# Depthwise outputs stored row by row inside their 8x8 blocks, with their scale moved to GpSimd, in an 8-core convolution and linear-attention kernel

## The chip, the cores and the metric

One Trainium2 chip, all 8 cores. Each core works on two of the sixteen images with its own copy of the weights, and the cores exchange nothing. The metric is the device time in microseconds of the slowest core. Five engines run side by side on a core: TensorE (PE in the rows; its weight loads are PEld), VectorE (DVE), ScalarE (ACT), GpSimd (POOL) and SyncE (SP), which only issues DMAs here. They wait for each other through semaphores.

## The reference

Two residual stages on x of shape (16, 64, 56, 56), both after a group norm. The first stage holds the change:

```
rep = silu(bn(conv3x3(x)) + bn(conv1x1(x)))
y   = rep + conv(x, dw7, groups=64) + conv(x, dwk, groups=64)   # two 7x7 depthwise
x   = x + silu(bn(y))
```

The second stage is linear attention over the 3,136 pixels of an image (elu+1 features, a layer norm, two hidden layers, a layer norm, a residual). It begins with a group norm over all pixels of the first stage's result, so nothing of it starts before the first stage has ended.

## The kernel before

A core holds its two images as 128 partitions (2 images x 64 channels) by 3,136 pixels. An image is cut into 7 strips of 8 rows (`NCH = 7`, 448 columns a strip, `cols(t)`), and each strip into 7 blocks of 8x8 pixels (`NB = 7`, `BLK = 8`).

**Depthwise path.** The two 7x7 filters are added, divided by their largest weight (`dw_scale`, one number a channel) and laid out as a table in DRAM, from which bands of taps come back (`bands`, in the tile `arena`). The normed image is transposed into windows (`t_hi`, `t_lo`, a high and a low half in fp16). For each channel TensorE then multiplies the windows (stationary, 128 columns) with the taps (moving, 128 columns: 64 pixels of a block, each with a high and a low half side by side, `h = 2`). Four matmuls a channel, 256 in all (L1128), fill 16 PSUM banks (`NBK = 16`, 4 channels a bank). In `bands` one pixel column of a block is a run of 8 pixels (16 fp16, 32 bytes); the next column begins `PITCH = 15` pixels, 60 bytes, further on. L1125 and L1127 walk the taps column by column, and a column along its run.

A bank is evicted by ScalarE (the low halves into `y_low`, L569) and VectorE (high plus low into `y_sb`, a view of `y_all`, L877, semaphore `yev_done`). After every fourth bank SP writes 16 channels to `y_dram` (L353), and reads them back as pixels of a strip (`back`, L348): partition = channel, and in a strip's 448 columns block after block, each with its 64 pixels in reverse and column by column. VectorE waits for all of them (`y_in`).

**Convolution path.** Seven strips of 3x3 convolution (36 matmuls each, L1111); two run ahead of the depthwise matmuls, five after them. ScalarE applies Silu to each (`convolved`, L546). As `yb` holds its pixels column by column, L546 writes `rep` in that order too: following elements of one instruction lie 8 floats, 32 bytes, apart (`block_order`).

**The end of the stage**, strip by strip: VectorE adds `dw_scale * yb` to `rep` (`add_depthwise`, L892, both read along memory), ScalarE takes Silu of it back into rows of pixels (`leave`, L578, which reads `rep` in 32-byte steps), GpSimd adds it to `xbuf` (L445, strips 0 to 5; VectorE the last one, L908), VectorE takes statistics (L761). ScalarE's order is written out by hand: leave 0 to 2, convolved 5, leave 3 to 5, convolved 6, leave 6. After the last statistics come the group norm and the attention.

**The start**: VectorE builds the table in nine steps (`tab_step`), then norms weights; TensorE sums squares of the weights by small matmuls with a matrix of ones (L1078 to L1081), and ScalarE reads the results out (`weight_norms`, L514 to L520) before it starts on the image (`pad`, L535, `high`, L541), on which VectorE's first `low` (L817) waits.

Of the kernel before, what the change touches and what calls it, by code (L numbers as in the profile page):

```python
# [87 lines left out]
def conv_and_linear_attention(nc, x, taps, conv_in, att_in, out):  # L88
# [6 lines left out]
    with ctx:  # L95
# [36 lines left out]
        dw_scale = sb("dw_scale", [P, 1])  # L132
        h_bias = sb("h_bias", [2 * C, 1])
# [40 lines left out]
        def cutter(room):  # L174
# [47 lines left out]
            sem(n) for n in ("set_step", "set_log", "set_ps", "set_sig", "conv_ready", "weights"))  # L222
        st_done, aggr_done, gm_ps, gd_done, gl_done, rstd_done = (
# [7 lines left out]
        y_in = sem("y_in")  # L231
# [28 lines left out]
        def block_order(tile, t):  # L260

            return tile[:, cols(t)].rearrange("p (k f) -> p k f", k=NB)[:, :, ::-1].rearrange("p k (c r) -> p r k c", r=BLK)
# [46 lines left out]
        def _(sp):  # L309
# [40 lines left out]
            for g in range(C // YG):  # L350
                cs = slice(g * YG, (g + 1) * YG)
                sp.wait_ge(yev_done, (g + 1) * YG // BKC)
                sp.dma_start(y_dram[:, cs, :], y_sb[:, cs, :]).then_inc(y_out[g], 16)  # L353
                if g >= 1:
                    back(g - 1)
# [79 lines left out]


# [50 lines left out]
        def _(act):  # L487
# [22 lines left out]
            def weight_norms():  # L510

                act.wait_ge(set_ps, 1)
                act.wait_ge(early, 4)
                nc.scalar.activation(h_bias[:, :], bank[5][:, 448:449], ACT.Copy).then_inc(set_sig, 1)  # L514
                nc.scalar.activation(conv_s[:, :], bank[5][:, 449:450], ACT.Ln, scale=NORM_DIV, bias=floor[:, 0:1]).then_inc(set_sig, 1)
                nc.scalar.activation(sig[:, :], bank[5][:, 450:454], ACT.Ln, scale=NORM_DIV, bias=floor[:, 0:1]).then_inc(set_sig, 1)
                nc.scalar.activation(sig_row[:, :], bank[6][:, 448:448 + C], ACT.Ln, scale=NORM_DIV, bias=floor[:, 0:1]).then_inc(set_sig, 1)
                act.wait_ge(set_sig, 4)
                for tile, power in ((sig_row, -0.5), (conv_s, -0.5), (sig, 0.5)):
                    nc.scalar.activation(tile[:, :], tile[:, :], ACT.Exp, scale=power).then_inc(set_sig, 1)  # L520
# [22 lines left out]
            def convolved(t):  # L543
                act.wait_ge(biased, 1)
                act.wait_ge(conv_ps, t + 1)
                nc.scalar.activation(block_order(rep, t), bank[6 + t % 2][:, 0:CH].rearrange("p (r k c) -> p r k c", r=ROWS, k=NB),  # L546
                                     ACT.Silu, scale=conv_s[:, 0:1],
# [28 lines left out]
            def leave(t):  # L576
                act.wait_ge(y_done, t + 1)
                nc.scalar.activation(yb[:, cols(t)].rearrange("p (r k c) -> p r k c", r=ROWS, k=NB), block_order(rep, t), ACT.Silu,  # L578
                                     scale=rsq[:, 2 * C + 2:2 * C + 3], bias=t3[:, 0:1]).then_inc(z_done, 1)
# [142 lines left out]
        def _(dve):  # L722
# [26 lines left out]
            assert steps["tab_step"] == TAB_STEPS  # L749

# [138 lines left out]
            def add_depthwise(t):  # L889
                dve.wait_ge(rep_done, t + 1)  # L890
                rv = rep[:, cols(t)]
                nc.vector.scalar_tensor_tensor(rv, yb[:, cols(t)], dw_scale[:, 0:1], rv, ALU.mult, ALU.add).then_inc(y_done, 1)  # L892
# [158 lines left out]
        def _(pe):  # L1051
# [28 lines left out]
            nc.tensor.matmul(bank[5][:, 450:454], ones[:, :], sq_l[:, :], start=True, stop=True)  # L1080
            nc.tensor.matmul(bank[5][:, 448:449], w1m_raw[0:C, :], V["ln1_b"][0:C], start=True, stop=True).then_inc(set_ps, 1)  # L1081
# [34 lines left out]
            def depthwise(k):  # L1116
# [3 lines left out]
                for c in range(k * BKC, (k + 1) * BKC):  # L1120
# [3 lines left out]
                    dst = bank[k % 4][:, (c % BKC) * n:(c % BKC + 1) * n].rearrange("p (c r h) -> p c r h", c=BLK, h=2)  # L1124
                    for s in range(2):  # L1125
                        taps = bands[:, c, s * ROWS:s * ROWS + BLK * PITCH, :].rearrange("p (c r) h -> p c r h", r=PITCH)[:, :, 0:BLK, :]
# [220 lines left out]
```

## Time and profile before

| what | us |
|---|---|
| median of 3 runs | 182.02 (181.04 to 183.76) |
| the profiled execution | 181.93 |
| its span on the slowest core, 3 (the others 174.5 to 179.3) | 179.9 |
| outside the span | 2.0 |

| engine | busy us | share of the span |
|---|---|---|
| TensorE matmul | 131.0 | 73% |
| TensorE weight load | 82.4 | 46% |
| VectorE | 129.6 | 72% |
| ScalarE | 96.9 | 54% |
| GpSimd | 73.2 | 41% |

The kernel goes through stages with different limits, so these shares tell little by themselves. The chain of work that ended last, followed back from the end of the span, says which engine or transfer held each stretch; the timeline and the busy times of a stretch say what lay beside it. Starts are in us from the start of the span. PEclk is TensorE's granted clock: 1.00 is 2.4 GHz, 0.50 is 1.2 GHz.

### The profile page before, as it was taken

Reading aid. Unit: us, or ns where it says so; the run is one execution under the profiler, and the core shown is the slowest. Engines: PE = TensorE matmul, PEld = TensorE weight load, DVE = VectorE, ACT = ScalarE, POOL = GpSimd, SP = SyncE. Lnnn points to the kernel's source line nnn. Section 1 sums busy time; section 2 is a strip of 40 time slices with the busy share of each in tenths; the row PEclk is TensorE's granted clock in tenths of the full one; section 3 lists DMA queues with packets and bytes.
Section 4 is the critical chain, followed back from the end, with each engine's and each line's share of the span. In section 5 each row is a group of like instructions: output and inputs, shape, how many; then the busy total and the mean of one; then the engine's idle time right before and its main releaser. Section 6 shows DMA issues by size and latency. Waiting matters only on the chain.

```text
span 179.9 us, 3113 instructions; the slowest of 8 cores (174.5 to 179.9 us)
## 1 busy us (share of the span) xinstructions
PE 131.0 (73%) x1123; PEld 82.4 (46%) x1123; DVE 129.6 (72%) x258; ACT 96.9 (54%) x187; POOL 73.2 (41%) x96
## 2 busy tenths in 40 slices
PE   0940587279199999999920798587795699989861
PEld 0730586136158998555710675355331334333320
DVE  0699899999993445100595549996879959999972
ACT  2121188521624443231788389893596279867761
POOL 8940069998500000000483059700677457505210
PEclk9997557957969999999995589999999789999999
DMA  4953899993000259978000000000000000011131
GB/s 119 234 205 81 156 174 178 181 170 53 16 12 4 90 138 165 164 107 62 0 0 0 0 4 0 0 5 0 4 0 0 0 2 21 1 47 58 58 117 58
DMA packets 17614, 12.08 MB, mean 67 GB/s; under 512 B 7288, under 2 KB 16056, under 8 KB 17600
## 3 DMA queue, kind: packets, MB, share of 16 engines
q1 hardware_dynamic: 17312, 11.06, 32.3%
q10 hardware_dynamic: 288, 0.83, 1.6%
q8 instruction: 9, 0.15, 0.4%
q14 instruction: 5, 0.04, 0.1%
HBM read 7.76 MB, written 3.30 MB: 61 GB/s over the span
## 4 chain that ended last, share of the span: by engine, by line
DVE 43%; PE 27%; DMA 11%; issue 9%; ACT 7%; POOL 1%; SPq 0%; DVEq 0%; ACTq 0%
PE bank L1128 8%; DVE moving L811 5%; DMA y_dram<-y_all 5%; DMA yb<-y_dram 4%; DVE bn L761 3%; DVE t_lo L817 3%; DMA taps_raw<-taps 3%; PE bank L1069 3%; DVE win_f L807 3%; PE bank L1111 3%; PE bank L1257 3%; DVE y_all L933 2%; DVE rep L892 2%; DVE xs_lo L1001 2%; DVE tab L746 2%
## 5 line engine op out<-in xcount | busy, mean ns | idle before, releaser
L1111 PE MATMUL bank<-pad,conv_w 128*64 128x448 f16 x252 | 28.5, 391 | 1.2 <-DMA pad<-moving 1.2
L1069 PE MATMUL bank<-ones 128*128 128x256 f16 x122 | 19.4, 327 | 4.9 <-POOL pair_off L389 4.3
L1111 PEld LDWEIGHTS bank<-pad,conv_w 128*64 128x64 f16 x252 | 15.6, 120 | 13.5 <-issue 5.3
L1069 PEld LDWEIGHTS bank<-ones 128*128 128x128 f16 x122 | 14.0, 118 | 8.8 <-POOL pair_off L389 4.3
L464 POOL TENSOR_TENSOR y_all<-y_all,arena 128x512 f32<-128x512 f32 (+3 forms) x8 | 8.2, 1024 | 20.8 <-ACT arena L628 20.8
L892 DVE SCALAR_TENSOR_TENSOR rep<-yb,dw_scale,rep 128x448 f32<-128x448 f32 x7 | 5.8, 854 | 14.2 <-DMA yb<-y_dram 13.5
L1095 PE MATMUL bank<-ident,win_f 128*112 128x128 f32 x56 | 9.9, 337 | 7.9 <-DVE win_f L807 4.3
L445 POOL TENSOR_TENSOR xbuf<-xbuf,yb 128x448 f32<-128x448 f32 x6 | 7.3, 1227 | 18.7 <-ACT yb L578 18.5
L546 ACT ACTIVATE rep<-bank,conv_b,conv_s 128x448 f32<-128x448 f32 x7 | 8.3, 1189 | 11.9 <-PE bank L1111 11.9
L541 ACT ACTIVATE t_hi<-bank 112x512 f16<-112x512 f32 x14 | 8.0, 597 | 12.3 <-PE bank L1095 12.2
L1128 PE MATMUL bank<-arena,t_hi 112*128 112x128 f16 x128 | 14.4, 218 | 0.0
L1128 PE MATMUL bank<-arena,t_lo 112*128 112x128 f16 x128 | 14.4, 217 | 0.0
L470 POOL TENSOR_TENSOR win_f<-arena,win_f 64x512 f16<-64x512 f32 (+3 forms) x8 | 8.6, 1078 | 12.8 <-DVE win_f L990 12.8
L877 DVE TENSOR_TENSOR y_all<-bank,y_low 98x256 f32<-98x256 f32 x16 | 6.8, 425 | 9.5 <-ACT y_low L569 9.5
L1061 PE MATMUL bank<-mv,pair_mean 128*128 128x2 f32 x4 | 1.2, 363 | 16.6 <-DVE mv L765 16.6
L1095 PEld LDWEIGHTS bank<-ident,win_f 128*112 128x112 f32 x56 | 8.3, 169 | 9.4 <-DVE win_f L807 4.8
L1128 PEld LDWEIGHTS bank<-arena,t_hi 112*128 112x128 f16 x128 | 12.3, 96 | 0.4 <-issue 0.4
L1128 PEld LDWEIGHTS bank<-arena,t_lo 112*128 112x128 f16 x128 | 12.3, 96 | 0.0
L578 ACT ACTIVATE yb<-rep,t,rsq 128x448 f32<-128x448 f32 x7 | 8.3, 1211 | 6.2 <-DVE rep L892 6.2
L431 POOL TENSOR_TENSOR moving<-win_f,pad 64x448 f16<-64x448 f32 x7 | 10.0, 1435 | 3.5 <-ACT pad L535 2.1
L1257 PE MATMUL bank<-win_f,w2c 128*64 128x512 f32 (+3 forms) x16 | 6.8, 509 | 5.6 <-DVE win_f L1008 3.3
L431 POOL TENSOR_TENSOR pad<-win_f,moving 64x448 f16<-64x448 f32 x7 | 10.2, 1461 | 0.5
(205 smaller groups left out, 351.0 us busy)
## 6 DMA issues: line engine op xcount, KB each, us to landing
arena<-table SPq DMA_DIRECT2D x16, 224.0 KB
y_dram<-y_all SPq DMA_DIRECT2D x4, 392.0 KB
yb<-y_dram SPq DMA_DIRECT2D x8, 196.0 KB, 6.6
xbuf<-x SPq DMA_DIRECT2D x3, 448.0 KB, 9.6
out<-xbuf SPq DMA_DIRECT2D x4, 256.0 KB, 2.0
pad<-moving SPq DMA_DIRECT2D x14, 58.0 KB, 4.5
conv_raw<-conv_in ACTq DMA_DIRECT2D x1, 456.0 KB, 5.6
att_raw<-att_in ACTq DMA_DIRECT2D x1, 352.0 KB, 9.1
```

Of the source, the lines that this page charges most:

```text
L431: nc.gpsimd.tensor_tensor(by_halves(inside(low[h], t)), in_bands(t, h), by_halves(inside(high[h], t)), ALU.subtract).then_inc(pad_done, 1)
L464: nc.gpsimd.tensor_tensor(q_all[:, span(n)], q_all[:, span(n)], rz[n % 2][:, 0:SIZES[n]], ALU.mult).then_inc(qz_done, 1)
L470: nc.gpsimd.tensor_tensor(x1_lo[n % 2][h, 0:w], mn[n % 2][h, 0:w], x1_hi[n % 2][h, 0:w], ALU.subtract).then_inc(ml1_done, 1)
L546: nc.scalar.activation(block_order(rep, t), bank[6 + t % 2][:, 0:CH].rearrange("p (r k c) -> p r k c", r=ROWS, k=NB), ACT.Silu, scale=conv ...
L578: nc.scalar.activation(yb[:, cols(t)].rearrange("p (r k c) -> p r k c", r=ROWS, k=NB), block_order(rep, t), ACT.Silu, scale=rsq[:, 2 * C + ...
L811: nc.vector.tensor_scalar(inside(moving[h], t), rows_of(xbuf[h, cols(t)]), x_stat[h, 3:4], x_stat[h, 4:5], ALU.mult, ALU.add).then_inc(pt1 ...
L892: nc.vector.scalar_tensor_tensor(rv, yb[:, cols(t)], dw_scale[:, 0:1], rv, ALU.mult, ALU.add).then_inc(y_done, 1)
L1069: nc.tensor.matmul(bank[5][:, 0:2 * P], idle[:, 0:P], idle, start=True, stop=True)
L1095: mm = nc.tensor.transpose(bank[g % 4][0:KIN, k * P:(k + 1) * P], window(g * TGRP + k), ident[:, :])
L1111: mm = nc.tensor.matmul(bank[6 + t % 2][h, 0:CH], conv_w[:, half, 3 * a + b, :], pads[img][:, t * ROWS + a:(t + 1) * ROWS + a, b:b + W], s ...
L1128: mm = nc.tensor.matmul(dst, tile[:, c, s * STRIP:s * STRIP + M], taps, start=(s == 0 and half == 0), stop=(s == 1 and half == 1))
L1257: nc.tensor.matmul(dst[0:C, 0:w], w2c[:, :], h0[:, 0:w], start=True, stop=True)
```

## The change

The pixels of a block leave TensorE row by row instead of column by column: `taps` and `dst` are rearranged so that the matmul goes through the 8 columns at one row before it goes to the next row. The two halves of a pixel (4 bytes) are still side by side; the next pixel of the moving operand is then 60 bytes away, in all 64 steps. The result is written to PSUM in running order, as before.

Both Silu instructions now read and write along memory: `rep` is kept in rows of pixels. VectorE's addition reads `yb` in the order of rows (runs of 8 floats, backward), as a plain tensor_tensor without the scale. The scale is applied by GpSimd, in place, to each evicted bank of `y_sb` (16 new instructions, 98x256), and SP's writes wait for it (`ysc_done` for `yev_done`). As the channel runs along the free axis there, the scale is needed as a row: VectorE puts `dw_scale` on a diagonal (`dw_diag`), a matmul with ones turns it into a row in all partitions, ScalarE copies it out (`dw_row`).

```diff
         def block_order(tile, t):
-            return tile[:, cols(t)].rearrange("p (k f) -> p k f", k=NB)[:, :, ::-1].rearrange("p k (c r) -> p r k c", r=BLK)
+            return tile[:, cols(t)].rearrange("p (k f) -> p k f", k=NB)[:, :, ::-1].rearrange("p k (r c) -> p r k c", r=BLK)
...
-                sp.wait_ge(yev_done, (g + 1) * YG // BKC)
+                sp.wait_ge(ysc_done, (g + 1) * YG // BKC)
...
             pool.wait_ge(pad_done, IMGS * NCH)
+            pool.wait_ge(row_done, 1)
+            for k in range(NBK):
+                pool.wait_ge(yev_done, k + 1)
+                ys = y_sb[:, k * BKC:(k + 1) * BKC, :]
+                nc.gpsimd.tensor_tensor(ys, ys, dw_row[0:NQ, k * BKC:(k + 1) * BKC].unsqueeze(2).broadcast_to([NQ, BKC, BLK * BLK]),
+                                        ALU.mult).then_inc(ysc_done, 1)
...
                 nc.scalar.activation(h_bias[:, :], bank[5][:, 448:449], ACT.Copy).then_inc(set_sig, 1)
+                nc.scalar.activation(dw_row[:, :], bank[5][:, 256:256 + C], ACT.Copy).then_inc(row_done, 1)
...
-                nc.scalar.activation(block_order(rep, t), bank[6 + t % 2][:, 0:CH].rearrange("p (r k c) -> p r k c", r=ROWS, k=NB),
-                                     ACT.Silu, scale=conv_s[:, 0:1],
+                nc.scalar.activation(rep[:, cols(t)], bank[6 + t % 2][:, 0:CH], ACT.Silu, scale=conv_s[:, 0:1],
                                      bias=conv_b[:, 0:1]).then_inc(rep_done, 1)
...
-                nc.scalar.activation(yb[:, cols(t)].rearrange("p (r k c) -> p r k c", r=ROWS, k=NB), block_order(rep, t), ACT.Silu,
-                                     scale=rsq[:, 2 * C + 2:2 * C + 3], bias=t3[:, 0:1]).then_inc(z_done, 1)
+                nc.scalar.activation(yb[:, cols(t)], rep[:, cols(t)], ACT.Silu, scale=rsq[:, 2 * C + 2:2 * C + 3], bias=t3[:, 0:1]).then_inc(z_done, 1)
...
+            dve.wait_ge(masks, 9)
+            step(nc.vector.tensor_scalar(dw_diag[:, :], ident[0:C, 0:C], dw_scale[0:C, 0:1], None, ALU.mult))
...
-                rv = rep[:, cols(t)]
-                nc.vector.scalar_tensor_tensor(rv, yb[:, cols(t)], dw_scale[:, 0:1], rv, ALU.mult, ALU.add).then_inc(y_done, 1)
+                rv = rep[:, cols(t)].rearrange("p (r k c) -> p r k c", r=ROWS, k=NB)
+                nc.vector.tensor_tensor(rv, rv, block_order(yb, t), ALU.add).then_inc(y_done, 1)
...
+            nc.tensor.matmul(bank[5][:, 256:256 + C], ones[0:C, :], dw_diag[:, :], start=True, stop=True)
             nc.tensor.matmul(bank[5][:, 448:449], w1m_raw[0:C, :], V["ln1_b"][0:C], start=True, stop=True).then_inc(set_ps, 1)
...
-                    dst = bank[k % 4][:, (c % BKC) * n:(c % BKC + 1) * n].rearrange("p (c r h) -> p c r h", c=BLK, h=2)
+                    dst = bank[k % 4][:, (c % BKC) * n:(c % BKC + 1) * n].rearrange("p (r c h) -> p r c h", c=BLK, h=2)
...
-                        taps = bands[:, c, s * ROWS:s * ROWS + BLK * PITCH, :].rearrange("p (c r) h -> p c r h", r=PITCH)[:, :, 0:BLK, :]
+                        taps = bands[:, c, s * ROWS:s * ROWS + BLK * PITCH, :].rearrange("p (c r) h -> p r c h", r=PITCH)[:, 0:BLK, :, :]
```

GpSimd's queue between the last piece of the convolution's low half (`pad<-win_f,moving`) and the residual additions, before:

```order
L431 TENSOR_TENSOR moving<-win_f,pad 64x8x56
L431 TENSOR_TENSOR pad<-win_f,moving 64x8x56
L440 MEMSET arena 128x4x2 x6
L445 TENSOR_TENSOR xbuf<-xbuf,yb 128x448 x6
L459 TENSOR_TENSOR xs_lo<-xs_f,xs_hi 128x512
```

and of the change:

```order
L434 TENSOR_TENSOR moving<-win_f,pad 64x8x56
L434 TENSOR_TENSOR pad<-win_f,moving 64x8x56
L443 TENSOR_TENSOR y_all<-y_all,dw_row 98x256 x16
L449 MEMSET arena 128x4x2 x6
L454 TENSOR_TENSOR xbuf<-xbuf,yb 128x448 x6
```

The sixteen scalings stand where GpSimd had only waited for the depthwise matmuls; the six memsets for the attention stand behind them.

TensorE's queue at the start, around the small matmuls that sum the squares of the weights, before:

```order
L1062 MATMUL bank<-mv,pair_off 128x1
L1078 MATMUL bank<-ones,sq_c 64x1 x2
L1079 MATMUL bank<-sq_c,ones 128x64
L1080 MATMUL bank<-sq_l,ones 128x4
L1081 MATMUL bank<-conv_raw,att_raw 128x1
L1069 MATMUL bank<-ones 128x256 x2
L1095 MATMUL bank<-ident,win_f 112x128 x12
```

and of the change:

```order
L1072 MATMUL bank<-mv,pair_off 128x1
L1088 MATMUL bank<-ones,sq_c 64x1 x2
L1089 MATMUL bank<-sq_c,ones 128x64
L1090 MATMUL bank<-sq_l,ones 128x4
L1091 MATMUL bank<-dw_diag,ones 128x64
L1092 MATMUL bank<-conv_raw,att_raw 128x1
L1079 MATMUL bank<-ones 128x256 x2
L1106 MATMUL bank<-ident,win_f 112x128 x12
```

One matmul of 64 columns has come in ahead of the one that releases ScalarE, and with it the first transposes of the image have moved back. The 256 depthwise matmuls keep their place and their number.

## Rows read from the trace of the kernel before

**Rows 1.** Chain that ended last, 48 to 108 us: start, us, what.
```profile
55.55 14.43 PE bank L1128 x256
...
70.86 8.13 DMA y_dram<-y_all
...
79.36 6.60 DMA yb<-y_dram
...
85.98 0.70 DVE rep L892
...
86.70 1.25 ACT yb L578
...
88.02 1.14 POOL xbuf L445
...
95.05 1.16 ACT rep L546
...
96.24 0.69 DVE rep L892
...
96.96 1.22 ACT yb L578
...
98.87 0.64 DVE bn L761
...
100.94 5.00 PE bank L1069 x30
```

**Rows 2.** Timeline of SP's DMA issues: start, us, engine, line, transfer, count.
```profile
63.71 0.32 SPq L353 DMA_DIRECT2D y_dram<-y_all  x1
...
68.02 1.41 SPq L348 DMA_DIRECT2D yb<-y_dram  x2
```

**Rows 3.** Busy time by stretch: us, engines' busy us, PEclk, DMA share, GB/s.
```profile
70.90:74.50 3.60, 3.60 (x40) 2.09 (x38) 1.40 (x6) 0.87 (x1) 0.00 (x0) 1.00 1.19 171
74.50:79.00 4.50, 4.50 (x50) 2.62 (x48) 0.00 (x0) 1.54 (x2) 0.00 (x0) 1.00 0.97 163
...
95.00:99.60 4.60, 0.00 (x0) 0.00 (x0) 3.10 (x6) 3.70 (x4) 1.13 (x1) 0.50 0.00 0
```

**Rows 4.** Timeline of TensorE, the five convolution strips behind the depthwise matmuls.
```profile
69.89 17.43 PE L1111 MATMUL bank<-pad,conv_w 128*64 128x448 f16 x180
```

**Rows 5.** ScalarE by line and form: shapes, count, busy us, mean ns, idle before.
```profile
L546 ACT ACTIVATE rep<-bank,conv_b,conv_s 128x448 f32<-128x448 f32 x7 | 8.3, 1189 | 11.9 <-PE bank L1111 11.9
L578 ACT ACTIVATE yb<-rep,t,rsq 128x448 f32<-128x448 f32 x7 | 8.3, 1211 | 6.2 <-DVE rep L892 6.2
...
L535 ACT ACTIVATE pad<-xbuf,x_stat 64x448 f16<-64x448 f32 x7 | 5.2, 748 | 0.0
```

**Rows 6.** The same view for VectorE and GpSimd.
```profile
L807 DVE TENSOR_SCALAR win_f<-xbuf,x_stat 128x448 f32<-128x448 f32 x7 | 5.1, 726 | 0.1
L464 POOL TENSOR_TENSOR y_all<-y_all,arena 128x512 f32<-128x512 f32 x4 | 5.1, 1263 | 3.6 <-ACT arena L628 3.6
...
L464 POOL TENSOR_TENSOR y_all<-y_all,arena 128x192 f32<-128x192 f32 x2 | 1.3, 642 | 15.9 <-ACT arena L628 15.9
...
L867 DVE TENSOR_SCALAR att_raw<-att_raw,inv 128x64 f32<-128x64 f32 x3 | 0.8, 252 | 0.1
...
L908 DVE TENSOR_TENSOR xbuf<-xbuf,yb 128x448 f32<-128x448 f32 x1 | 0.6, 626 | 0.7 <-ACT yb L578 0.7
```

**Rows 7.** Timelines of TensorE, ScalarE and VectorE from 21 to 26 us.
```profile
21.16 0.69 PE L1079 MATMUL bank<-sq_c,ones 64*128 64x64 f32 x2
21.78 0.59 PE L1080 MATMUL bank<-sq_l,ones 128*128 128x4 f32 x2
...
23.27 0.32 ACT L517 ACTIVATE sig_row<-bank,floor 128x64 f32<-128x64 f32 x1
...
24.95 0.60 ACT L541 ACTIVATE t_hi<-bank 112x512 f16<-112x512 f32 x1 [0.22 <-PE bank L1095]
...
25.66 0.69 DVE L817 TENSOR_TENSOR t_lo<-bank,t_hi 112x512 f16<-112x512 f32 x1
```

More of the change, by code:

```diff
@@ L132, in conv_and_linear_attention @@
         dw_scale = sb("dw_scale", [P, 1])
+        dw_diag = sb("dw_diag", [C, C])
+        dw_row = sb("dw_row", [P, C])
         h_bias = sb("h_bias", [2 * C, 1])
@@ L222, in conv_and_linear_attention @@
             sem(n) for n in ("set_step", "set_log", "set_ps", "set_sig", "conv_ready", "weights"))
+        row_done = sem("row_done")
         st_done, aggr_done, gm_ps, gd_done, gl_done, rstd_done = (
@@ L230, in conv_and_linear_attention @@
         y_out = [sem(f"y_out{g}") for g in range(C // YG)]
-        y_in = sem("y_in")
+        y_in, ysc_done = sem("y_in"), sem("ysc_done")
         conv_ps, rep_done, y_done, z_done, x1_done = (
```

## The prediction

> **What bounds the kernel now.** I read the chain that ended last first, cut to the stage that the change touches, then the timelines beside it. The chain runs [rows 1]: 256 depthwise matmuls, 14.43 us, 56.4 ns each; eviction of the last bank, done at 70.85; the last write to DRAM, 8.13; the last read back, 6.60, landing at 85.96; then VectorE's first addition and the strip-by-strip end of the stage, until the last statistics end at 99.51. The reader should see three pieces. From 55.5 to 70.9 TensorE bounds: it has no gap. From 70.9 to 86.0 the transfers bound, and they are late because the DMA engines are full (share about 1 [rows 3]) with the earlier groups: from the last eviction to the last landing it takes 85.96 - 70.85 = 15.1 us. How long would it take with less of a backlog? The second write was issued at 63.71, and its read-back, which waits for it, at 68.02, 4.3 us later [rows 2]; with 0.4 for issue and 6.6 for the last read that is 11.3. So 3.8 us of the 15.1 are backlog. TensorE's five convolution strips [rows 4] end at 87.3, long before they are needed. From 86.0 to 99.5 additions, Silu, residual additions and statistics hand over to each other: 13.5 us.
>
> **The change, part by part.** The profiled execution took 181.93 (span 179.9 and 2.0 around it), next to the median of 182.02, so the sum is made on 181.93.
>
> *The start.* VectorE's `dw_diag` is one more 64-column tensor_scalar in a queue without gaps; such a one took 252 ns [rows 6], so 0.3 with its step. TensorE's new matmul has the shape of L1079, whose successor started 0.62 later [rows 7]; ScalarE's copy of 64 columns costs about 0.2 (L517's whole duration is 0.32). Together the first `high` (24.95) starts about 0.8 later. VectorE's first `low` starts at 25.66, 0.11 after that `high` ended, so of the 0.8 about 0.1 is covered by VectorE's own work and about 0.7 becomes a wait, on top of the 0.3. At least 0.3 and at most 1.0; VectorE has other work on either side that can take some of it back: I take 0.8.
>
> *The depthwise matmuls.* They keep their number and their columns; what changes is how the moving operand lies in memory. Before, 16 fp16 stood in a row; now each pair of 4 bytes stands alone, 60 bytes from the next. The trace has no TensorE instruction that reads so. Bounds: below, nothing, as TensorE skips from row to row of 56 pixels in L1111 without an idle stretch [rows 4], and VectorE's L807, which writes in 32-byte steps, took 726 ns where L908 took 626 for as many elements along memory [rows 6]. From above, ScalarE: its two Silu instructions step 32 bytes an element, L546 on the writing and L578 on the reading side, and take 1,189 and 1,211 ns, where L535, also 448 elements with scale and bias from tiles, takes 748 along memory [rows 5]. That is 441 to 463 ns over 448 elements, 0.98 to 1.03 ns for each access that stands alone. TensorE today goes through a pair in 56.4 / 64 = 0.88 ns, about ScalarE's pace of an element, so I take ScalarE's row as the nearer one: 64 pairs x 0.98 = 63 ns a matmul, 119 instead of 56, and 256 x 63 ns = +16.1 us. Were it paid by each of the 128 columns, it would be +32.
>
> What that does behind it: the banks would come every 1.9 us instead of 0.9, the DMA engines would no longer be full, and the 3.8 us of backlog would go: 16.1 - 3.8 = 12.3 reach the stage's end. The five convolution strips start later as well (17.43 us), but they end some 17 us after the last depthwise matmul, while the last one is needed only some 21 after it: about 13 for eviction, scaling and transfers, and eight more until ScalarE has reached strip 6.
>
> *GpSimd's scaling.* Between 192 columns at 642 ns and 512 at 1,263 (L464, the same operation) a bank of 256 comes to 0.77 [rows 6]. Fifteen of sixteen lie beside TensorE's next banks; the last stands between the last eviction and the last write: +0.8 with its semaphore. The memsets behind it are for the attention, 20 us later.
>
> *Silu and the addition.* Along memory I take 750 ns (L535) for 1,189 and 1,211: 0.45 less each, 14 times. Five of the seven convolved strips are done before 86 and hide behind transfers. Of the nine from 86.0 on, three stand bare on the chain [rows 1]: the first leave (86.70), the last convolved (95.05) and the last leave (96.96): 1.35. Between them GpSimd's six residual additions at 1.14 or more follow each other and VectorE's additions and statistics share the time, so only part of the six others counts: replaying this stretch with 750 ns I come from 13.5 to 11.5, so -2.0. At least 0 (if Silu itself is slow), at most 9 x 0.45 = 4.0. VectorE's addition becomes a tensor_tensor (626 ns along memory, L908 [rows 6]; L892's two bare ones were 0.69 and 0.70 [rows 1]); its `yb` now runs backward in runs of 8 floats, which no row shows. Below, no difference; above, 0.98 ns for each of 448 elements, 0.4 an instruction. I take none, by the nearer L908.
>
> Sum: +0.8 +16.1 -3.8 +0.8 -2.0 = +11.9, 193.8 us.
>
> **Rivals.**
>
> *TensorE reads the pairs at full pace.* Then the sum is 0.8 + 0.8 - 2.0 = -0.4: 181.5, no slower. For it: a pair is still 4 adjacent bytes, and L807's steps cost little. Against it: both of ScalarE's rows. It decides below about 30 ns more a matmul: there 256 x 30 ns = 7.7, less 3.8 of backlog and 0.4, is the 3.6 us that are 2%. The Trainium skill (Advanced Engine Details and Errata, SBUF Cachelines) has a rule that speaks for it: full performance as long as at least two accesses fall on one 16-byte line, and the two halves of a pixel are two such accesses. By that rule the time would be this rival's, 181.5; ScalarE's steps of 32 bytes, one access a line, agree with the rule's other side.
>
> *GpSimd becomes the bound.* If TensorE keeps its pace, a bank comes every 0.90 us and a scaling takes 0.77. If VectorE's work beside it stretched it to L464's 1.26, sixteen would fall 16 x 0.36 = 5.8 behind: 187.3. It decides from 0.90 on. Against it: in that stretch VectorE has nothing but the evictions to do.
>
> *Silu itself is slow*, not its steps: then the -2.0 falls away, 195.8 or, with TensorE at pace, 183.5. For it: 1,189 and 1,211 are nearly equal though one writes and the other reads in steps. The Trainium skill (ScalarE: Activation LUTs, Step-by-step) says that ScalarE's rate doesn't depend on the function; no row here shows Silu along memory.
>
> *Everything is gained.* TensorE at pace, all nine Silu savings on the chain (-4.0), the start at 0.3, GpSimd 0.8, and TensorE's clock, which falls to 0.50 while it waits for the statistics [rows 3], falls later, so that part of the 30 matmuls behind them (5.00 us [rows 1]) runs at 2.4 GHz: 1.2 at most. -4.1: 177.8.
>
> **How the numbers follow.** TensorE clearly slowed 0.53; pairs at full pace 0.37, with or without Silu's gain; GpSimd the bound 0.04; everything gained 0.06. What a measurement of this kernel can tell from no change is about 2%, 3.6 us. The likeliest case gives 193.8; its own range is 186 to 197, from 87 ns a matmul to 130. Beyond it lie 160 ns and more (about 0.1). The whole range has to reach over the full-pace case down to 179, and leaves out about 0.07 below and 0.1 above. Faster 0.06, the same 0.37, slower 0.53 + 0.04 = 0.57.
>
> **What would show each step.** The depthwise matmuls' stretch in the chain (14.43 now, about 30 then, TensorE still without a gap), the spacing of ScalarE's evictions (0.9 or 1.9), the time from the last eviction to the last landing (15.1 now, about 12.1 with the scaling then), the Silu rows' mean (750 or 1,200), the scaling's mean (0.77), VectorE's first `low` (25.66 now, about 26.6 then), and the time from the first addition to the last statistics (13.5 or 11.5). The prediction is wrong if a depthwise matmul stays near 56 ns; everything else here is worth 2 us or less.

## The result and the profile after

The changed kernel takes 195.19 us (median of 5 runs, 194.37 to 195.66), the kernel before on the same chip 183.29 (5 runs, 181.04 to 183.91): a ratio of 1.0837 with a 95% interval of 1.0659 to 1.1014. The ratios and intervals, here and below, are those on record for executions in the faster of the chip's two states, while the medians count all executions (195.19 / 183.29 = 1.065). On the 182.02 us that the prediction started from this is 182.02 x 1.0837 = 197.3, 3.5 above the forecast of 193.8 and just above the 197 at which its range ends. The sign and the main cause are as forecast; two terms of the sum were mis-sized by about 2 us each, in opposite directions, and one of them, the start, missed its own bounds.

The chain of the changed kernel that ended last (core 7, span 193.4), in the same form as [rows 1]:

```profile
58.37 28.45 PE bank L1139 x256
...
87.76 0.62 POOL y_all L443
...
88.40 4.07 DMA y_dram<-y_all
...
92.83 7.15 DMA yb<-y_dram
...
100.01 0.64 DVE rep L902
...
101.51 6.75 POOL xbuf L454 x5
...
111.30 0.64 DVE bn L771
...
113.37 5.68 PE bank L1079 x30
```

The 256 depthwise matmuls start 2.82 us later (55.55 before) and take twice as long, 111.1 ns each for 56.4. TensorE's granted clock is 1.00 from 60 to 86 us, so it is not the clock that halves the pace. The last write takes 4.07 for 8.13: the DMA share while it runs is 0.73, where it was about 1 before [rows 3]. From 101.51 on GpSimd's residual additions follow each other for 6.75 us, so that they, and no Silu, set the pace at the end of the stage.

The rows by line and form (busy us, mean ns, then idle time before them), which answer to [rows 5] and [rows 6]:

```profile
L443 POOL TENSOR_TENSOR y_all<-y_all,dw_row 98x256 f32<-98x256 f32 x16 | 9.8, 612 | 28.9 <-DVE y_all L887 28.9
L902 DVE TENSOR_TENSOR rep<-rep,yb 128x448 f32<-128x448 f32 x7 | 5.7, 843 | 10.3 <-DMA yb<-y_dram 10.3
L556 ACT ACTIVATE rep<-bank,conv_b,conv_s 128x448 f32<-128x448 f32 x7 | 5.0, 718 | 13.6 <-PE bank L1122 13.6
L587 ACT ACTIVATE yb<-rep,t,rsq 128x448 f32<-128x448 f32 x7 | 5.1, 756 | 6.2 <-DVE rep L902 6.2
```

Silu along memory takes 718 and 756 ns, as the 750 taken from [rows 5]. VectorE's addition has the mean that it had before (854). GpSimd's scaling takes 612 ns and waits 28.9 us in all.

From the one chain to the other the profiled span goes from 179.9 to 193.4, and this is where the 13.5 us come from:

| piece | before | after | measured | predicted |
|---|---|---|---|---|
| first depthwise matmul on the chain | 55.55 | 58.37 | +2.8 | +0.8 |
| the 256 matmuls | 14.43 | 28.45 | +14.0 | +16.1 |
| their end to the last write's issue | 69.98 to 70.86 | 86.82 to 88.40 | +0.7 | +0.8 |
| that issue to the first addition | 15.12 | 11.61 | -3.5 | -3.8 |
| first addition to the end of the last statistics | 13.53 | 11.93 | -1.6 | -2.0 |
| from there to the end | 80.39 | 81.46 | +1.1 | 0 |
| sum | | | +13.5 | +11.9 |

The +1.1 in the last piece is no part of the change: in both kernels some cores need about 80.2 us there and others about 81.3, and the slowest core of before happened to be one of the first sort.

### The profile page after: what moved, and what is told of

Read it like the earlier page. It is cut to its first block, busy times and chain, and to the rows that moved or that the text cites. A ratio compares the mean times of both kernels' runs of the same rounds, so it can differ in the third digit from the quotient of the medians.

```text
span 193.4 us, 3136 instructions; the slowest of 8 cores (183.3 to 193.4 us)
## 1 busy us (share of the span) xinstructions
PE 148.3 (77%) x1125; PEld 98.3 (51%) x1125; DVE 129.5 (67%) x259; ACT 90.9 (47%) x188; POOL 83.2 (43%) x112
## 4 chain that ended last, share of the span: by engine, by line
PE 37%; DVE 35%; DMA 8%; issue 7%; ACT 6%; POOL 4%; SPq 0%; DVEq 0%; ACTq 0%
PE bank L1139 15%; DMA yb<-y_dram 4%; POOL xbuf L454 3%; PE bank L1079 3%; DVE moving L821 3%; DVE t_lo L827 3%; PE bank L1122 3%; PE bank L1268 3%; DVE bn L771 3%; DMA taps_raw<-taps 2%; DMA y_dram<-y_all 2%; DVE xs_lo L1011 2%; DVE tab L754 2%; DVE win_f L817 2%; PE bank L1244 2%
## 5 line engine op out<-in xcount | busy, mean ns | idle before, releaser
L1122 PE MATMUL bank<-pad,conv_w 128*64 128x448 f16 x252 | 29.0, 397 | 0.6 <-DMA pad<-moving 0.6
L1139 PE MATMUL bank<-arena,t_lo 112*128 112x128 f16 x128 | 28.4, 288 | 0.0
L1139 PE MATMUL bank<-arena,t_hi 112*128 112x128 f16 x128 | 28.4, 288 | 0.0
L1079 PE MATMUL bank<-ones 128*128 128x256 f16 x122 | 20.2, 336 | 5.0 <-POOL pair_off L392 4.3
L443 POOL TENSOR_TENSOR y_all<-y_all,dw_row 98x256 f32<-98x256 f32 x16 | 9.8, 612 | 28.9 <-DVE y_all L887 28.9
L1079 PEld LDWEIGHTS bank<-ones 128*128 128x128 f16 x122 | 14.4, 122 | 9.3 <-POOL pair_off L392 4.3
L578 ACT ACTIVATE y_low<-bank 98x256 f32<-98x256 f32 x16 | 6.1, 383 | 21.9 <-PE bank L1139 21.9
L1139 PEld LDWEIGHTS bank<-arena,t_hi 112*128 112x128 f16 x128 | 14.5, 113 | 0.4 <-issue 0.4
L1139 PEld LDWEIGHTS bank<-arena,t_lo 112*128 112x128 f16 x128 | 14.5, 113 | 0.0
L902 DVE TENSOR_TENSOR rep<-rep,yb 128x448 f32<-128x448 f32 x7 | 5.7, 843 | 10.3 <-DMA yb<-y_dram 10.3
L556 ACT ACTIVATE rep<-bank,conv_b,conv_s 128x448 f32<-128x448 f32 x7 | 5.0, 718 | 13.6 <-PE bank L1122 13.6
```

Of the source, the lines that this page charges most:

```text
L443: nc.gpsimd.tensor_tensor(ys, ys, dw_row[0:NQ, k * BKC:(k + 1) * BKC].unsqueeze(2).broadcast_to([NQ, BKC, BLK * BLK]), ALU.mult).then_inc( ...
L1079: nc.tensor.matmul(bank[5][:, 0:2 * P], idle[:, 0:P], idle, start=True, stop=True)
L1122: mm = nc.tensor.matmul(bank[6 + t % 2][h, 0:CH], conv_w[:, half, 3 * a + b, :], pads[img][:, t * ROWS + a:(t + 1) * ROWS + a, b:b + W], s ...
L1139: mm = nc.tensor.matmul(dst, tile[:, c, s * STRIP:s * STRIP + M], taps, start=(s == 0 and half == 0), stop=(s == 1 and half == 1))
```

## Experiments on the depthwise walk

The forecast cause of the doubled stage is that TensorE's moving operand comes in lone pairs of 4 bytes, 60 bytes apart. Against it stands what lies behind TensorE, GpSimd's scaling above all; and if it is the jumps, they might cost as much on the writing side. Four kernels take the change apart.

**Columns again.** The changed kernel, with TensorE's old walk and VectorE reading `yb` in steps instead:

```diff
-return tile[:, cols(t)].rearrange("p (k f) -> p k f", k=NB)[:, :, ::-1].rearrange("p k (r c) -> p r k c", r=BLK)
+return tile[:, cols(t)].rearrange("p (k f) -> p k f", k=NB)[:, :, ::-1].rearrange("p k (c r) -> p r k c", r=BLK)
...
-        dst = bank[k % 4][:, (c % BKC) * n:(c % BKC + 1) * n].rearrange("p (r c h) -> p r c h", c=BLK, h=2)
+        dst = bank[k % 4][:, (c % BKC) * n:(c % BKC + 1) * n].rearrange("p (c r h) -> p c r h", c=BLK, h=2)
...
-            taps = bands[:, c, s * ROWS:s * ROWS + BLK * PITCH, :].rearrange("p (c r) h -> p r c h", r=PITCH)[:, 0:BLK, :, :]
+            taps = bands[:, c, s * ROWS:s * ROWS + BLK * PITCH, :].rearrange("p (c r) h -> p c r h", r=PITCH)[:, :, 0:BLK, :]
```

> The changed kernel with TensorE's walk put back: taps and result column by column, as before; GpSimd's scaling and both Silu along memory stay, VectorE's addition now reads yb in 32-byte steps. Theory A (the lone 4-byte pairs of the moving operand double the matmul): 256 matmuls back to about 14.4 us (56 ns), time 181 to 185, as the start's cost and GpSimd's last scaling stay and the end of the stage is shorter by about 1.6. Rival B (the matmuls wait for something else that is new, such as GpSimd or the new row): they stay near 28.4 us and the time near 195. VectorE's addition: 626 to 850 ns if its steps cost nothing, up to 0.4 us more if they cost what ScalarE's did.

185.79 us, ratio 1.0252 (1.016 to 1.0343). By line and form (of the matmuls the half with `t_hi`; the half with `t_lo` is alike, here and below):

```profile
L1139 PE MATMUL bank<-arena,t_hi 112*128 112x128 f16 x128 | 14.4, 218 | 0.0
...
L902 DVE TENSOR_TENSOR rep<-rep,yb 128x448 f32<-128x448 f32 x7 | 8.4, 1219 | 12.7 <-DMA yb<-y_dram 12.7
```

The two halves alternate and their matmuls overlap, so a group's busy time is the length of the stage: 14.4 us, full pace, with GpSimd's scaling still in (612 ns here too). So GpSimd was not the bound in the changed kernel. The steps of 32 bytes that ScalarE got rid of now cost VectorE 1219 - 843 = 376 ns an addition, 0.84 ns an element, and the piece from the first addition to the statistics grows to 14.55 us; the whole kernel lies 0.8 above the range expected.

**The order alone.** The kernel before with only the row walk and the block order that goes with it; `dw_scale`, Silu's operands and the start stay:

```diff
-return tile[:, cols(t)].rearrange("p (k f) -> p k f", k=NB)[:, :, ::-1].rearrange("p k (c r) -> p r k c", r=BLK)
+return tile[:, cols(t)].rearrange("p (k f) -> p k f", k=NB)[:, :, ::-1].rearrange("p k (r c) -> p r k c", r=BLK)
...
-        dst = bank[k % 4][:, (c % BKC) * n:(c % BKC + 1) * n].rearrange("p (c r h) -> p c r h", c=BLK, h=2)
+        dst = bank[k % 4][:, (c % BKC) * n:(c % BKC + 1) * n].rearrange("p (r c h) -> p r c h", c=BLK, h=2)
...
-            taps = bands[:, c, s * ROWS:s * ROWS + BLK * PITCH, :].rearrange("p (c r) h -> p c r h", r=PITCH)[:, :, 0:BLK, :]
+            taps = bands[:, c, s * ROWS:s * ROWS + BLK * PITCH, :].rearrange("p (c r) h -> p r c h", r=PITCH)[:, 0:BLK, :, :]
```

> The kernel before with TensorE's walk alone changed to rows (and block_order to match); no scaling by GpSimd, no new row at the start; Silu reads and writes runs of 8 floats backward. Theory A: 256 matmuls 28.4 us, Silu 720 to 760 ns, and about 191 to 192.5, that is the changed kernel less what its start (2 to 3 us) and GpSimd's last scaling (0.7) cost. Rival C (the start's later beginning of the depthwise matmuls in the changed kernel's profile was chance or clock, not the new row): 194 to 195. Rival B: matmuls at 56 ns, about 181.

193.53 us, ratio 1.0695 (1.0553 to 1.0837). By line and form:

```profile
L1128 PE MATMUL bank<-arena,t_hi 112*128 112x128 f16 x128 | 28.4, 288 | 0.0
...
L578 ACT ACTIVATE yb<-rep,t,rsq 128x448 f32<-128x448 f32 x7 | 5.1, 756 | 7.4 <-DVE rep L892 7.4
L546 ACT ACTIVATE rep<-bank,conv_b,conv_s 128x448 f32<-128x448 f32 x7 | 5.0, 718 | 13.8 <-PE bank L1111 13.8
```

The walk alone doubles the stage. The time is above the 191 to 192.5 expected: without the new row at the start the slowest core (1) still begins its depthwise matmuls at 57.27 us, which the experiments on the start explain. And Silu, which here still reads or writes through the block order, only now in runs of 8 floats that go backward, has its 718 and 756 ns: it was the single steps of 32 bytes that made it slow, not the function and not the order.

**PSUM takes the rows.** TensorE reads along the runs, as before, and only its output is placed in row order, each pair of 8 bytes 64 bytes from the next. Once as an edit of the changed kernel (shown), and once of the kernel before, with the same line for `dst`, the new block order and nothing else of the change:

```diff
-        dst = bank[k % 4][:, (c % BKC) * n:(c % BKC + 1) * n].rearrange("p (r c h) -> p r c h", c=BLK, h=2)
+        dst = bank[k % 4][:, (c % BKC) * n:(c % BKC + 1) * n].rearrange("p (r c h) -> p c r h", c=BLK, h=2)
...
-            taps = bands[:, c, s * ROWS:s * ROWS + BLK * PITCH, :].rearrange("p (c r) h -> p r c h", r=PITCH)[:, 0:BLK, :, :]
+            taps = bands[:, c, s * ROWS:s * ROWS + BLK * PITCH, :].rearrange("p (c r) h -> p c r h", r=PITCH)[:, :, 0:BLK, :]
```

> The changed kernel, but TensorE reads the taps along their runs as before and puts the rows in order on the writing side: pairs of 8 bytes in PSUM, 64 bytes apart. Everything else of the change stays. Theory A with writes free: matmuls 56 ns, 181 to 184. Theory D (a lone pair costs on the writing side too): 111 ns or more, 195 or more.

> The kernel before with only the writing side of the matmul changed (pairs of 8 bytes in PSUM in the order of rows) and block_order to match; no GpSimd scaling, no new row; Silu in runs of 8 floats backward. Theory A with writes free: matmuls 56 ns, Silu 720 to 760 ns, no cost at the start: 180 to 181.5, below the kernel before. Theory D: matmuls 111 ns, 191 to 193.

184.08 us, ratio 1.0158 (1.0062 to 1.0255), and 183.15, ratio 1.0152 (1.0015 to 1.0289). The stage in the one, then in the other, by line and form:

```profile
L1139 PE MATMUL bank<-arena,t_hi 112*128 112x128 f16 x128 | 14.4, 217 | 0.0
```

```profile
L1128 PE MATMUL bank<-arena,t_hi 112*128 112x128 f16 x128 | 14.4, 218 | 0.0
```

Writing pairs apart costs nothing; reading them apart costs the whole 14 us. But the second of these kernels has before's start, full pace and the faster Silu (12.09 us from first addition to statistics instead of 13.53), and yet gains nothing, where 180 to 181.5 was expected. The cores of the profiled execution show where the gain went: seven have spans of 171.1 to 177.8 us, one has 181.0. What holds that one is the subject of the experiments on the start.

## Experiments on the length of a piece

All four are the changed kernel with another walk over the same number of columns, each timed in one execution. The pixels come out in another order, or others are read than the convolution wants, so these kernels leave out the right result and only the time of the stage counts.

**Pieces of 8 and of 16 bytes** (2 or 4 neighbouring pixels of a column, then the next column, 60 bytes on). With 2, and with 4 in their place:

```diff
-        dst = bank[k % 4][:, (c % BKC) * n:(c % BKC + 1) * n].rearrange("p (r c h) -> p r c h", c=BLK, h=2)
+        dst = bank[k % 4][:, (c % BKC) * n:(c % BKC + 1) * n].rearrange("p (q c f) -> p q c f", c=BLK, f=4)
...
-            taps = bands[:, c, s * ROWS:s * ROWS + BLK * PITCH, :].rearrange("p (c r) h -> p r c h", r=PITCH)[:, 0:BLK, :, :]
+            taps = bands[:, c, s * ROWS:s * ROWS + BLK * PITCH, :].rearrange("p (c r) h -> p c r h", r=PITCH)[:, :, 0:BLK, :].rearrange("p c (q r) h -> p q c (r h)", r=2)
```

> The changed kernel, but TensorE walks each block in pieces of two neighbouring pixels (8 bytes) and then jumps 60 bytes to the next column; the pixels of a block come out in another order, so the numbers differ and only times count. Measured so far: 56.4 ns a matmul with runs of 32 bytes (8 jumps), 111.1 ns with lone pairs of 4 bytes (64 jumps). Theory 'each jump has a price': a line through the two gives 48.6 + 0.977 ns x jumps, so 32 jumps make 79.9 ns and the 256 matmuls 20.4 us. Theory 'only a lone pair is slow': two neighbours are enough for full pace, 56 ns and 14.4 us. Theory 'full pace needs 16 bytes or more': still 111 ns and 28.4 us.

> The same with pieces of four neighbouring pixels (16 bytes); again another order of the pixels, only times count. Theory 'each jump has a price': 16 jumps, 64.2 ns and 16.4 us for the 256 matmuls. Theory 'only a lone pair is slow': 56 ns and 14.4 us. Theory 'full pace needs 16 bytes or more': 14.4 us here, where the pieces of 8 bytes still take 28.4 us.

**Every other and every fourth pixel** of one row (pairs 8 or 16 bytes apart). With `e=2`; for every fourth `e=4`, in two passes over the row:

```diff
-        dst = bank[k % 4][:, (c % BKC) * n:(c % BKC + 1) * n].rearrange("p (r c h) -> p r c h", c=BLK, h=2)
+        dst = bank[k % 4][:, (c % BKC) * n:(c % BKC + 1) * n].rearrange("p (n h) -> p n h", h=2)
...
-            taps = bands[:, c, s * ROWS:s * ROWS + BLK * PITCH, :].rearrange("p (c r) h -> p r c h", r=PITCH)[:, 0:BLK, :, :]
+            taps = bands[:, c, 0:2 * BLK * BLK, :].rearrange("p (n e) h -> p n e h", e=2)[:, :, s, :]
```

> The changed kernel, but TensorE reads every other pixel of one row of the bands, 4 bytes of each 8, in running order (other pixels than the depthwise convolution wants, only times count): lone pairs again, as in the changed kernel, but two of them lie within any 16 bytes, where there they are 60 bytes apart. Theory 'near is enough' (what counts is whether the next access falls on the same short stretch of SBUF): 56 ns a matmul, 14.4 us for the 256. Theory 'only neighbours are read together' (any gap costs): 111 ns and 28.4 us.

> The changed kernel, but TensorE reads every fourth pixel of one row of the bands, 4 bytes of each 16, in running order and in two passes (other pixels than the depthwise convolution wants, only times count). Every other pixel (8 bytes from one to the next) took 57.9 ns a matmul, pairs 60 bytes apart 111.1 ns, pieces of 8 bytes 60 bytes apart 73.5 ns. Theory 'two words on one 16-byte line, or half pace': no two pairs lie on a line here, 111 ns and 28.4 us for the 256. Theory 'a long jump is what costs': 16 bytes is a short jump, 56 to 60 ns and about 14.8 us.

The stage in these four, by line, in the order 8 bytes, 16 bytes, every other, every fourth:

```profile
L1139 PE MATMUL bank<-arena,t_hi 112*128 112x128 f16 x128 | 18.8, 237 | 0.0
```

```profile
L1139 PE MATMUL bank<-arena,t_hi 112*128 112x128 f16 x128 | 15.2, 221 | 0.0
```

```profile
L1139 PE MATMUL bank<-arena,t_hi 112*128 112x128 f16 x128 | 14.8, 218 | 0.0
```

```profile
L1139 PE MATMUL bank<-arena,t_hi 112*128 112x128 f16 x128 | 29.8, 295 | 0.0
```

The whole kernels took 185.82, 184.65 and 184.17 us beside 181.74 for before, and the last 195.34 beside 183.66. Over 256 matmuls the stages are 73.4, 59.4, 57.8 and 116.4 ns. Lone pairs 8 bytes apart run close to full pace, lone pairs 16 bytes apart at half or a little less: it is not the long jump that costs, nor that the pairs don't touch, but that no second pair lies near. Pieces of 8 bytes already win back 69% of the loss ((111.1 - 73.4) / (111.1 - 56.4)), pieces of 16 nearly all. The Trainium skill (Advanced Engine Details and Errata, SBUF Cachelines) asks for at least two accesses on a 16-byte line. The trace agrees if one access is a word of 4 bytes, that is a whole pixel of two fp16: two on a line at 57.8 ns, one at 116.4. In the prediction I counted the pixel's halves as two accesses, which made the rule speak for full pace. The middle sizes are fitted by none of the theories: a fixed price a jump expected 79.9 and 64.2, "only lone pairs are slow" 56 and 56, and if one piece of 8 bytes in four falls across two lines (columns are 60 bytes apart), 0.75 x 56.4 + 0.25 x 111.1 = 70.1. The exact law stays open.

## Experiments on the start

The other miss of the prediction is the first depthwise matmul, +2.8 where +0.8 was forecast. The first `low` comes at 26.40 for 25.66, as foreseen; the other 2 us arise between 45 and 58 us. VectorE's timeline of the changed kernel there (core 7), GpSimd's and TensorE's:

```profile
47.08 0.18 DVE L868 RECIPROCAL inv<-sig 128x4 f32<-128x4 f32 x1
47.29 1.13 DVE L869 TENSOR_TENSOR h_bias<-h_bias,inv 128x1 f32<-128x1 f32 x1
48.45 1.32 DVE L870 TENSOR_SCALAR w2c<-w2c,sig 128x64 f32<-128x64 f32 x1
49.80 0.16 DVE L871 TENSOR_TENSOR sig_qk<-sig 128x1 f32<-128x1 f32 x1
...
50.19 2.48 DVE L827 TENSOR_TENSOR t_lo<-bank,t_hi 112x512 f16<-112x512 f32 x4
```

```profile
47.16 1.24 POOL L434 TENSOR_TENSOR moving<-win_f,pad 64x448 f16<-64x448 f32 x1 [1.40 <-ACT pad L545]
48.48 1.24 POOL L434 TENSOR_TENSOR pad<-win_f,moving 64x448 f16<-64x448 f32 x1
```

```profile
51.03 1.93 PE L1106 MATMUL bank<-ident,win_f 128*112 128x128 f32 x8 [5.07 <-DVE t_lo L827]
52.89 5.47 PE L1122 MATMUL bank<-pad,conv_w 128*64 128x448 f16 x36
```

`h_bias` is one element a partition and takes 1.13 us: it starts after GpSimd's subtraction and ends as that ends (48.42 and 48.40), and `w2c` ends with the second one (49.77 and 49.72). These are two of VectorE's twelve small steps on the attention's weights and scales (thirteen instructions, as one step is done for each half of the partitions), which stand ahead of its last `t_lo`; on the slowest core of before the same two took 0.16 and 0.25. TensorE waits 5.07 us for `t_lo`, and the granted clock behind the wait is at the lower level, 0.50 or 1.2 of 2.4 GHz. By stretch (engines PE, PEld, DVE, ACT, POOL, then PEclk, DMA share, GB/s):

```profile
51.00:53.00 2.00, 1.97 (x10) 1.66 (x12) 1.90 (x4) 0.60 (x2) 0.00 (x0) 0.50 0.00 0
53.00:58.30 5.30, 5.30 (x37) 2.51 (x37) 3.22 (x11) 0.60 (x1) 0.00 (x0) 0.65 0.01 3
```

In the kernel before (core 3, the slowest) only the last of the twelve is caught, and TensorE's wait is shorter:

```profile
46.94 0.16 DVE L861 TENSOR_TENSOR sig_qk<-sig 128x1 f32<-128x1 f32 x1
47.14 1.18 DVE L862 TENSOR_TENSOR sig_qkv<-sig_qk,sig 128x1 f32<-128x1 f32 x1
48.36 3.87 DVE L817 TENSOR_TENSOR t_lo<-bank,t_hi 112x512 f16<-112x512 f32 x6
```

```profile
47.07 1.24 POOL L431 TENSOR_TENSOR moving<-win_f,pad 64x448 f16<-64x448 f32 x1 [2.13 <-ACT pad L535]
```

```profile
49.19 1.67 PE L1095 MATMUL bank<-ident,win_f 128*112 128x128 f32 x8 [3.63 <-DVE t_lo L817]
50.79 4.75 PE L1111 MATMUL bank<-pad,conv_w 128*64 128x448 f16 x36
```

So of the 2.82 us by which the first depthwise matmul is later, 0.82 are there when the steps begin (44.66 for 43.84), 1.02 come from the steps themselves (5.50 us for 4.48) and 0.98 from their end to the first matmul, where TensorE runs at the lower clock for longer.

On these two cores the steps begin 0.8 us later than before, GpSimd's pair only 0.09 later (47.16 for 47.07): it waits for ScalarE's `pad`, which stands right behind a Silu that is now 0.46 us shorter. So two of the change's own effects push the pair under the steps. The pair's place differs between cores by more than that, from 45.5 to 50.1 us in the changed kernel, so the cores have to be counted. Of the eight one has such a stretched step before, five have them after, and these five have the longest spans. The traces of the other kernels go the same way: the six further ones with both effects (columns again, PSUM rows in the changed kernel, and the four with another length of a piece) have five or six such cores each; the order alone and PSUM in row order alone, which have the shorter Silu and not the later steps, have two each. In PSUM in row order alone one of the two is the core with the 181.0 us (`w2c` 1.32 us, TensorE's wait 5.08).

The theory: this collision delays the slowest core. The test moves the twelve steps behind VectorE's last `t_lo`, in three kernels: with PSUM in row order (the edit of before), in the changed kernel, and in the kernel before.

```diff
+            for t in range(NCH - 2, HB):
+                for g in GROUPS_AT[t]:
+                    low(g)
             dve.wait_ge(zeroed, 2)
...
             step(nc.vector.tensor_tensor(sig_qkv[:, :], sig_qk[:, :], sig[:, 2:3], ALU.mult))
-            for t in range(NCH - 2, HB):
-                for g in GROUPS_AT[t]:
-                    low(g)
```

> The version that keeps the walk of before and lets PSUM take the rows (183.15 against 182.99 us for the kernel before, but spans of 171 to 178 us on seven cores and 181.0 us on one), with one move: VectorE's twelve small weight steps stand behind its last pair of window subtractions (t_lo) and not ahead of it. Theory 'collision': what held the slowest core is that GpSimd's last pair of subtractions falls on those small steps and stretches one or two of them from about 0.2 to 1.2 us, so t_lo comes late, TensorE waits longer ahead of its eight transposes, and its granted clock falls. Then no core starts its depthwise matmuls later than about 53.5 us on a start of 25.7 us, and the time falls by 2 to 5 us, to 178 to 181 us. Rival 'the scatter is from the DMA at the start': the move changes nothing, 183 us, and some core still starts its depthwise matmuls at 55 to 57 us. Rival 'the steps are needed early': the steps' readers wait in their place, depthwise starts earlier but the end does not move, 183 us.

> The changed kernel with the same move of VectorE's twelve small steps. Theory 'collision': the depthwise matmuls start 2 to 4 us earlier on the cores that had them at 57 to 58 us, and the time falls from 195.2 to 191 to 193 us; the matmuls still take 28.4 us. Rival 'scatter of the DMA': 195 us, starts at 57 to 58 us on five or six cores as before the move.

> The kernel before with the same move and nothing else. Theory 'collision': one or two cores of eight had the stretched steps, which here cost less (about 1 us) since the slower Silu kept GpSimd's pair away from them: 181.5 to 183 us against 183, ratio 0.99 to 1.00. Rival 'scatter of the DMA': no change, ratio 1.00.

| kernel | us | ratio to before | without the move |
|---|---|---|---|
| PSUM in row order, moved | 179.74 | 0.9881 (0.9821 to 0.9941) | 1.0152 (1.0015 to 1.0289) |
| changed kernel, moved | 189.41 | 1.0426 (1.0366 to 1.0485) | 1.0837 (1.0659 to 1.1014) |
| kernel before, moved | 181.51 | 0.9953 (0.9905 to 1.0001) | 1 |

The move takes four per cent from the changed kernel and hardly anything from the kernel before, and the intervals with and without it are apart in the first two. The changed kernel gains more than the 2 to 4 us expected (5.8 in the medians), for a reason that follows. Its slowest core (core 1) after the move, TensorE, VectorE and GpSimd:

```profile
46.96 1.22 PE L1106 MATMUL bank<-ident,win_f 128*112 128x128 f32 x8 [0.20 <-DVE t_lo L827]
48.11 3.64 PE L1122 MATMUL bank<-pad,conv_w 128*64 128x448 f16 x36
```

```profile
48.34 2.48 DVE L827 TENSOR_TENSOR t_lo<-bank,t_hi 112x512 f16<-112x512 f32 x4 [0.93 <-ACT t_hi L551]
50.74 0.21 DVE L863 TENSOR_REDUCE tmp<-att_raw 128x1 f32<-128x64 f32 x1
```

```profile
47.96 1.27 POOL L434 TENSOR_TENSOR moving<-win_f,pad 64x448 f16<-64x448 f32 x1 [2.21 <-ACT pad L545]
49.30 1.28 POOL L434 TENSOR_TENSOR pad<-win_f,moving 64x448 f16<-64x448 f32 x1
```

TensorE waits 0.20 us for 5.07, its convolution strip takes 3.64 for 5.47 at a granted clock of 1.00, and the depthwise matmuls start at 51.7 us for 58.3. On all eight cores no step is stretched and the spans lie within 184.5 to 187.6 us, where they were 183.3 to 193.4. VectorE's `t_lo`, which reads one operand from PSUM, runs beside GpSimd's pair at 0.62 us each and isn't stretched. The Trainium skill (GPSIMD Engine Reference, Specifications) says that GpSimd shares its SBUF interfaces with VectorE and contends with instructions that take two inputs from SBUF or use both ports; here `h_bias` with two inputs from SBUF is held and `t_lo` with one is not, so the trace agrees. The step `sig` (L867, a maximum with a constant, so one input from SBUF) is held too, 1.25 us for 0.17 on core 1 of the changed kernel; whether it uses both ports no run here shows.

The move takes away two things at once, the collision and the 3.45 us that the steps take undisturbed ahead of `t_lo`. A core of the changed kernel itself separates them. On core 4 the steps begin at 44.72, as late as on core 7, but GpSimd's pair comes at 50.09, behind them, and no step is stretched:

```profile
49.16 1.22 PE L1106 MATMUL bank<-ident,win_f 128*112 128x128 f32 x8 [0.27 <-DVE t_lo L827]
50.31 3.64 PE L1122 MATMUL bank<-pad,conv_w 128*64 128x448 f16 x36
```

Its depthwise matmuls start at 53.9 us, 4.4 ahead of core 7, and its span is 189.8 us for 193.4. So of the 6.6 us that the move brings on the slowest core, about 4.4 go with the collision and the lower clock behind it, and about 2.2 with the steps being out of the way. The clock's own share is not separated, and a stretched step is not the only thing that goes with a lower clock: cores 0 and 2 of the kernel before have none, and were granted about 0.7 in that strip.

The move gives something back: the steps now stand ahead of the first eviction. That is why the kernel before gains so little (1.5 us in the medians). Its slowest core (1) starts the depthwise matmuls at 51.9 us for 55.5, but needs 16.3 us for them instead of 14.4, where the changed kernel, at half the pace, still needs 28.5. In the PSUM kernel (core 0) the first eviction comes 4.55 us after the first depthwise matmul (52.87), and TensorE runs out of free banks:

```profile
57.42 0.76 DVE L877 TENSOR_TENSOR y_all<-bank,y_low 98x256 f32<-98x256 f32 x2
```

```profile
57.90 0.23 PE L1128 MATMUL bank<-arena,t_hi 112*128 112x128 f16 x1 [1.28 <-DVE y_all L877]
```

**All behind the evictions.** So the last kernel also puts the sixteen evictions ahead of the twelve steps and of the attention weights' scaling and first cuts:

```diff
+            for k in range(NBK):
+                evacuate(k)
             dve.wait_ge(zeroed, 2)
...
                 cut_halves(wq_w[h, 0, n], wq_w[h, 1, n], qkv_f[h, 0, :])
-            for k in range(NBK):
-                evacuate(k)
```

> The version with PSUM in row order and VectorE's twelve small steps behind its last t_lo, and now these steps, the scaling of the attention weights and its first cuts all behind the sixteen evictions (y_all). There the first eviction came at 57.42 us, 4.55 us after the first depthwise matmul, for 1.68 us in the kernel before, and TensorE idled 1.3 us for it. Theory 'the eviction was late': the last eviction comes 16.6 us after the first product (before: 14.93 + 1.68) or less where it was 16.4 us, TensorE no longer idles, the depthwise stage ends 1.3 us earlier, and the time falls by about 1 us, 178.5 us and ratio 0.98 to before. Rival 'it is the DMA or Silu behind the stage that takes it up': the same 179.7 us, ratio 0.988. Rival 'the weights are late for the attention': TensorE waits for them behind the norm, 181 us or more.

178.45 us, ratio 0.9811 (0.9679 to 0.9943): the whole interval lies below 1, and far below that of the changed kernel. It overlaps that of the version ahead of it (0.9821 to 0.9941), so the time alone doesn't show the gain over that one; the chain on the slowest core does show the stage with no gap, the last eviction starting 67.05 - 52.18 = 14.9 us after the first product, where it was 69.26 - 52.87 = 16.4:

```profile
52.18 14.43 PE bank L1128 x256
...
67.05 0.44 DVE y_all L855
67.48 0.02 issue
67.50 8.35 DMA y_dram<-y_all
```

The DMA's backlog is back (8.35 us), so behind the stage this version is bounded where the kernel before was, by the transfers of the depthwise result. No run has the old order of pixels with all these steps behind the evictions, so how much of the 1.9% is the row order's and how much the move's is not shown.

## Why the prediction came out as it did

- *The depthwise matmuls* (+16.1 forecast, +14.0 measured). The mechanism is the one forecast, shown by the order alone and by PSUM in row order. ScalarE's 0.98 ns a lone access was too dear: TensorE's pace is about halved, 54.7 ns over 64 pairs, 0.85 ns a pair.
- *The start* (+0.8 forecast, "at least 0.3 and at most 1.0", +2.8 measured) is the step that failed. The added instructions cost what was said, 0.74 us at the first `low`. What was missing is that a delay does not pass through a stage unchanged: it moved VectorE's steps under GpSimd's subtractions, and behind TensorE's longer wait the granted clock was lower for longer. The prediction ended the count at the first `low`, 30 us ahead of the first depthwise matmul, and costed Silu's saving there at nothing, although the Silu of the first strip stands ahead of the `pad` that GpSimd waits for. With the steps moved, the changed kernel takes 189.41 us; its one core with the late start and no collision has a span of 189.8 for 193.4.
- *The backlog* (-3.8 forecast, -3.5 measured), *the last scaling* (+0.8 and +0.7) and *Silu* (-2.0 and -1.6) hold. Silu's part was bounded by GpSimd's additions, five in 6.75 us.
- *VectorE's backward runs* were taken as free and are: 843 ns for 854.
- *The rivals.* Full pace fell, and with it my reading of the 16-byte rule. GpSimd as the bound fell: 612 ns a bank, full pace beside it. Silu slow by itself fell: 718 and 756 ns. "Everything is gained" fell with the first.
- *The numbers.* The two mis-sized terms, -2.1 and +2.0, nearly cancel, which is luck. The profiled execution's 195.19 us lies 1.4 above the forecast, most of it the 1.1 of the last piece, which is no part of the change. The other 2.1 of the 3.5 come from the reference and not from a step of the sum: by the quotient of all medians, 1.065, the 182.02 us become 193.8, the forecast itself, and no two of the times given for the pair yield more than 195.66 / 181.04 = 1.081. So the total decides little here; the pieces of the chain say where the prediction was wrong.

## What to carry to other kernels

If a layout has to be turned around a matmul, turn it on the output side: pairs of 8 bytes scattered in PSUM were free, pairs of 4 bytes gathered from SBUF halved TensorE's pace. ScalarE paid 1.0 ns for each element read or written alone in 32 bytes, and VectorE, when the same steps were moved to its addition, 0.84, so moving them from one engine to another only moved the bill. It is no rule for every instruction: VectorE's L807 writes in such steps and took 726 ns where 626 were needed along memory [rows 6]. And before a delay or a saving early in a program is costed one to one, look at which instructions of VectorE and GpSimd will lie beside each other afterwards: in this kernel tiny steps ahead of a critical one cost several us that no sum over the instructions showed.

## What the runs showed that was not expected

- TensorE's moving operand: 56.4 ns in runs of 32 bytes, 59.4 in pieces of 16, 73.4 in pieces of 8, 111.1 in lone pairs 60 bytes apart, 116.4 in pairs 16 bytes apart, but 57.8 in pairs 8 bytes apart.
- VectorE's steps of one element a partition took 1.13 to 1.18 us for 0.16 while GpSimd subtracted beside them, and ended as its instruction ended.
- A saving in ScalarE (0.46 us a Silu) helped to bring about a loss of several us on VectorE and TensorE.
